# Moving a round's stores, the load of the expert lists and a one-hot comparison in a fused embedding, attention and mixture-of-experts kernel

**Trace summary.** How to read it: one execution, slowest core, us unless ns; L and a number is a source line. 1 busy time by engine, 2 the same in 40 slices (tenths; PEclk the granted TensorE clock), 3 DMA queues, 4 the chain that set the end, 5 groups by cost and what they waited for, 6 DMA issues and landing times.

```text
span 678.3 us, 10697 instructions
## 1 busy us (share of the span) xinstructions
PE 566.7 (84%) x2384; PEld 339.8 (50%) x2385; DVE 293.0 (43%) x867; ACT 165.4 (24%) x430; POOL 253.9 (37%) x232
## 2 busy tenths in 40 slices
PE   0579989279899981589999999999999999999768
PEld 0535757147576660245555555555555555556322
DVE  4747767057585857213322333333233233322222
ACT  0305354035362721011111111111121111111102
POOL 2020332120505056424454454444554444545500
PEclk9889999759998996599999999999999999999969
DMA  8103999910000000329889898999999898983356
GB/s 252 49 16 111 379 277 257 338 49 0 31 15 31 15 31 0 84 92 256 264 265 272 263 262 263 271 275 273 282 283 266 262 263 259 245 231 79 58 180 235
DMA packets 62908, 124.43 MB, mean 183 GB/s; under 512 B 16639, under 2 KB 20735, under 8 KB 62768
## 3 DMA queue, kind: packets, MB, share of 16 engines
q1 hardware_dynamic: 45600, 104.13, 48.0%
q0 software_dynamic: 17296, 20.16, 14.2%
HBM read 103.13 MB, written 38.39 MB: 209 GB/s over the span
## 4 chain that ended last, share of the span: by engine, by line
PE 35%; issue 22%; DMA 20%; DVE 11%; POOL 6%; DVEq 3%; ACT 1%; POOLq 0%; SPq 0%; ACTq 0%
DMA wo_nat<-xn_rows,gidx 14%; PE bank L1228 14%; PE bank L1251 9%; POOL expert_lists L490 4%; PE bank L1215 3%; DVEq L974 3%; PE bank L1267 2%; DMA wq_nat<-xn_rows,gidx 2%; PE bank L1244 2%; PE bank L1026 2%; DMA expert_lists<-list_rec,dest 1%; POOL w_row L479 1%; DVE wkv_nat L1006 1%; DMA y_odd_rows<-ids_row_i,sidx 1%; DVE ids_row_i L788 1%
## 5 line engine op out<-in xcount | busy, mean ns | idle before, releaser
L1228 PE MATMUL bank<-room,wo_nat 128*128 x520 | 179.0, 487 | 1.0 <-ACT wo_nat L643 0.9
L1251 PE MATMUL bank<-room,picked 96*128 x256 | 120.5, 593 | 0.0
L1228 PEld LDWEIGHTS bank<-room,wo_nat 128*128 128x128 f32 x520 | 93.5, 190 | 53.1 <-issue 1.4
L983 DVE SCALAR_TENSOR_TENSOR is_e<-bank,lists,attn 128x192 f32<-128x192 f32 x65 | 27.2, 418 | 157.1 <-ACT attn L649 157.1
L649 ACT ACTIVATE attn<-bank 128x192 f32<-128x192 f32 x65 | 21.5, 331 | 267.4 <-PE bank L1228 267.4
L533 POOL DMA_INDIRECT wo_nat<-xn_rows,gidx x34 | 35.6, 1048 | 84.2 <-DVE wkv_nat L1006 71.1
L490 POOL DMA_INDIRECT expert_lists<-list_rec,dest x48 | 54.1, 1128 | 32.8 <-DVE my_slot L839 20.6
L533 POOL DMA_INDIRECT wq_nat<-xn_rows,gidx x34 | 35.6, 1047 | 78.8 <-DVE gidx L977 44.1
L1251 PEld LDWEIGHTS bank<-room,picked 96*128 96x128 f32 x256 | 44.2, 193 | 30.8 <-issue 30.8
L643 ACT COPY wo_nat<-bank 128x512 f32<-128x512 f32 x66 | 38.7, 586 | 52.4 <-PE bank L1215 48.2
L616 ACT ACTIVATE wq_nat<-bank,negmax 128x128 f32<-128x128 f32 x160 | 45.2, 372 | 15.0 <-DVE negmax L862 14.9
(11 more groups left out here) (241 smaller groups left out, 760.5 us busy)
## 6 DMA issues: line engine op xcount, KB each, us to landing
room<-in_L_ffn_w_gate_dram SPq DMA_DIRECT2D x64, 384.0 KB, 4.3
room<-in_L_ffn_w_up_dram SPq DMA_DIRECT2D x64, 384.0 KB, 7.7
room<-in_L_ffn_w_down_dram SPq DMA_DIRECT2D x64, 384.0 KB, 16.3
xn_rows<-zeros SPq DMA_DIRECT2D x1, 4096.0 KB, 13.9
y_even_rows<-zeros SPq DMA_DIRECT2D x1, 4096.0 KB, 25.2
y_odd_rows<-zeros SPq DMA_DIRECT2D x1, 4096.0 KB, 29.1
out_dram<-wq_nat SPq DMA_DIRECT2D x16, 256.0 KB, 2.0
room<-y_even_rows SPq DMA_DIRECT2D x3, 512.0 KB, 6.3
```

The costliest lines, as they stand in the source:

```text
L1228: last = mm(bank[2 + u][:, 0:2 * I], xgT[u][:, c, :], wgu[:, bass.ds(slot, 1), :, c * I:(c + 1) * I].rearrange("p o w i -> p (o w) i"), st ...
L1251: last = mm(bank[6 + u % 2][:, :], hidT[u % 2][:, c, :], wdn[:, bass.ds(slot, 1), c * D:(c + 1) * D].rearrange("p o n -> p (o n)"), start= ...
```

**Old kernel.**

| | before |
|---|---|
| median of 3 runs | 681.79 us (679.93 to 685.35) |
| profiled execution, its own time | 680.1 us |
| its span | 678.3 us |
| busy: TensorE, VectorE, ScalarE, GpSimd | 84%, 43%, 24%, 37% |
| chain that ended last | TensorE 35%, issue 22%, DMA 20%, VectorE 11%, GpSimd 6% |
| stores of h2 and of xn | 5 and 5, 256 KB each, median 2.0 and 2.1 us to landing |
| one-hot comparison (L963) | starts at 270.62, 2.27 us; four copies (L968) from 273.59, 2.68 us busy |
| first list load (L523, 128 KB) | starts at 278.05, 2.4 us to landing |
| second list load (L405, 960 KB as listed) | starts at 280.49, 5.6 us to landing |
| filler matmuls of TensorE (L1026) after the lists | start at 280.60, 7.27 us |

**Computes.**

```python
W_eff = W.at[token_indices].add(delta_values.reshape(512, 64).T)
h = W_eff[x]                                     # x: (16, 128) token ids, h: (16, 128, 512)
h = h + attention(layernorm(h), w_q, w_k, w_v, w_o)      # 32 heads, 8 key/value heads, no mask, no positions
t = layernorm(h).reshape(-1, 512)
scores = softmax(t @ gate_weight.T)              # 64 experts
topk_w, topk_idx = top_k(scores, 8);  topk_w = topk_w / sum(topk_w)
out = sum over the 8 experts e of a token: topk_w * ((silu(t @ w_gate[e]) * (t @ w_up[e])) @ w_down[e])
return h + out
```

**Patch.** The stores of h2 and xn leave SyncE, where they had a loop of their own, and are issued by ScalarE, within its round, between its copy of h and the exponential of the logits. SyncE takes over the first list load, which was GpSimd's, and both list loads follow each other directly; the first brings four chunks of the lists instead of two. VectorE makes the gather indices of four tiles, instead of two, ahead of the first gate. VectorE's one-hot comparison waits until GpSimd has issued the last scatter of list records; GpSimd no longer waits for these scatters to land.

```diff
@@ SyncE
-            sp.wait_ge(rows_cleared, 32)
-            with sp.Fori(0, ntiles) as n:
-                sp.wait_ge(h2_ready, n * 2 + 2)
-                sp.dma_start(y_even[bass.ts(n, P), :], h2[:, :]).then_inc(h2_stored, 16)
-                sp.wait_ge(xn2_ready, n + 1)
-                sp.dma_start(xn_dram[bass.ts(n, P), :], xn[:, :]).then_inc(rows_stored, 16)
...
+            hold(sp, lists_scattered, ntiles * (16 * TOPK) + 16 * TOPK, held)
+            sp.dma_start(lists[:, 0:4 * E, :].rearrange("p (c e) t -> p c (e t)", e=E), list_rows[:, 0:4, :]
+                         ).then_inc(lists_in, 16)
+            sp.dma_start(lists[:, 4 * E:, :].rearrange("p (c e) t -> p c (e t)", e=E), list_rows[:, 4:, :]
+                         ).then_inc(other_lists_in, 16)
             sp.wait_ge(table_ready, 1)
             for s in range(2):
                 landed(1, s)
 
-            sp.wait_ge(lists_in, 16)
-            sp.dma_start(lists[:, 2 * E:, :].rearrange("p (c e) t -> p c (e t)", e=E), list_rows[:, 2:, :]
-                         ).then_inc(other_lists_in, 16)
@@ GpSimd
             scatter_lists(range(TOPK))
-            lists_done(ntiles)
-
-            pool.dma_start(lists[:, 0:2 * E, :].rearrange("p (c e) t -> p c (e t)", e=E), list_rows[:, 0:2, :]
-                           ).then_inc(lists_in, 16)
+            pool.sem_inc(lists_sent, 1)
@@ ScalarE, in its round
                 transposed_queries(n + 1)
+                act.wait_ge(rows_cleared, 32)
+                hold(act, h2_ready, n * 2 + 2, held)
+                act.dma_start(y_even[bass.ts(n, P), :], h2[:, :]).then_inc(h2_stored, 16)
+                hold(act, xn2_ready, n + 1, held)
+                act.dma_start(xn_dram[bass.ts(n, P), :], xn[:, :]).then_inc(rows_stored, 16)
                 act.wait_ge(lmax_ready, n + 1)
@@ VectorE
+            dve.wait_ge(lists_sent, 1)
             tt(pick[:, :, :], place[:, :].unsqueeze(2).broadcast_to([P, B, P]),
                col[:, 0:P].unsqueeze(1).broadcast_to([P, B, P]), ALU.is_equal).then_inc(places_ready, 1)
...
-            for g in range(2):
+            for g in range(4):
                 gather_rows(column(g), g)
             gate(0, 0)
             dve.wait_ge(other_lists_in, 16)
-            for g in range(2, 4):
-                gather_rows(column(g), g)
```

More of the change, by code:

```diff
@@ L313, in dedup_moe_lm_tower @@
         lists_in = sem("lists_in")
+        lists_sent = sem("lists_sent")
         rows_cleared = sem("rows_cleared")
```

**Estimate beforehand.** The prediction took the kernel, where the change acts, as bound by a chain of dependences and, once, by a queue. 681.8 - 15.2 + 0.5 - 1.5 = 665.6 us; it predicted 665.5 us, between 660 and 672 us.

**Effect.** The kernel now needs 3.1% less time.

The changed kernel takes 661.57 us (median of 4 runs, 658.53 to 671.25), the kernel before 680.86 us (4 runs). The ratio is 0.9689, with a 95% interval of 0.9623 to 0.9756; it leaves out the one disturbed run of 671.25 us, which the median counts. In a second comparison the ratio was 0.9721 (0.9663 to 0.9778): 662.57 against 682.10 us. By the ratios the gain is thus 21.2 us in the first comparison (0.0311 x 680.86) and 19.0 us in the second; the medians lie 19.3 and 19.5 us apart. The profiled execution took 662.53 us, span 661.0 us.

What follows compares the result with a forecast made beforehand.

Steps and rivals of the forecast that it cites:

- The main cause: VectorE's second-round write of h2 waits 19.55 us for a store behind SyncE's loads and clears; ScalarE's queue removes the wait.
- what the stall costs: Token-row gathers on the chain: spacing 52.06 us with the stall, 36.82 us without; all 15.2 us expected back.
- a wait of 2.44 us in the fourth round: VectorE before overwriting h2 in the fourth round: claimed to be the same wait for the store, 2.44 us.
- ScalarE's issues: Between ScalarE's copy of h and the exponential: two 0.33 us issues per round, at most about 1 us, taken as 0.5.
- The feared way to a slower kernel: ScalarE's issue blocked by full transfer engines, 19.19 us in each of the first two rounds: about 700 us; slower chance 0.05.
- The comparison: At the seam: scatter returns from 2.46 to about 1.0 us, but comparison and copies end near 280.7 us; no gain.
- The third and fourth gathers: They no longer wait for second list load and first gate; TensorE's third-tile waits, 1.46 to 2.08 us, go: 1.5 us.

**Why the forecast was right in its cause and too small in its size.**

The forecast was 665.5 us, a gain of 16.3 us from 681.8 us. It came 3 to 5 us short: by the ratios of the runs the gain was 21.2 us in the first comparison and 19.0 us in the second.

**The main cause, confirmed.** The kernel gained because the first round's store of h2 no longer stands in SyncE's queue behind eight experts' loads and a clear of 4 MB. Before, VectorE waited 19.55 us for that store before it could write h2 in the second round; now it waits 1.01 us, and for TensorE. Moving the two stores of a round to ScalarE, and nothing else, took the kernel from 682.33 to 666.28 us (ratio 0.9753), and again from 682.10 to 663.90 us: 16 to 18 us of the 19 to 21. Putting them back, with all the rest of the change kept, gave 680.53 us against 682.33 us (ratio 0.9998) and a wait of 19.66 us.

**It was the place in the queue, not the load of the transfer engines.** With the stores left on SyncE but the clear moved behind the first two, the same bytes moved in the same stretch; the wait fell from 19.55 to 9.66 us and the time by 9.7 us, to 673.02 us. On ScalarE's queue the store was issued 18 us sooner (at 90.13 instead of 108.49 us, since SyncE first had the loads and the clear to issue) and landed 7.6 us after its issue, amid the same loads. The load was felt too, since a store without it lands in 2.0 us, but it was no longer in VectorE's way. The Trainium skill says in DMA: Bandwidth & Descriptors (Queues, rings and completion order) that each transfer engine takes turns between the queues it has work for, a packet at a time. The trace agrees: the store on the second queue took 7.6 us from issue to landing under load, not the 28.1 us that it took behind the others.

**The step that failed: what the stall costs.** The forecast took it from the spacing of GpSimd's gathers of token rows, 52.06 us with the stall and 36.82 us without, and got 15.2 us. It should have read 18.7 us. Under the load these gathers are a poor mark of a round: GpSimd issues the next one only when the list records of the round have landed, and that took 7.5 us from issue in the first round, where it is 2.1 us once the load is gone. So the gather at 97.71 us came late, 8.94 us after the round's last scatter began, where the one at 186.59 us came after 6.62 us and waited for VectorE. VectorE's reduction of the routing ranks followed the late gather after 14.35 us, where it takes 17.21 us behind the gather at 149.77 us and 16.60 us behind that at 186.59 us. By that reduction the stalled round lasts 54.92 us and the one after it 36.21 us: the stall costs 18.7 us, and the change takes 18.74 us off this round. Of the 3.5 us that the forecast missed, 2.86 us (17.21 - 14.35) lie at the late gather and 0.61 us (17.21 - 16.60) at the last one; what made the second difference was not traced. The wait itself went down by 18.54 us (19.55 - 1.01), and both numbers stand in VectorE's rows of the kernel before, the second one round later. The other 0.20 us lie between that write and the next reduction (30.29 and 30.09 us), the lower clock behind the stall included. The forecast also took a wait of 2.44 us in the fourth round for a wait for the store; it was for TensorE, and no term rested on it.

**ScalarE's issues: 0.5 us forecast, nothing found.** The issues, 0.40 and 0.37 us in the first round, run beside ScalarE's own copies (90.13 us is inside the copy from 89.78 us), the idle time ahead of the exponential is 1.29 us as before 1.30 us, and the two undisturbed rounds last 36.18 and 36.20 us, as before 36.21 us. The feared way to a slower kernel, an issue on ScalarE blocked by full transfer engines as SyncE's was for 19.19 us, did not happen: the second round's store was issued on ScalarE in 0.34 us at 126.35 us, while the clear was still under way on SyncE. And on SyncE itself the issue fell to 0.34 us when the clear was no longer ahead of it.

**The comparison: wrong in the mechanism, right in the sum.** The forecast had it start behind the last scatter, shrink the stretched scatter to 1.0 us, and gain nothing because the copies then end last. In fact it still started 0.28 us after VectorE began the last operation on its table, at 253.55 us, ahead of the sixth of eight scatters, which took 2.73 us: GpSimd's bare semaphore increment, written behind the last scatter, took effect before three of them had started. Made to wait in earnest, by a small fill on GpSimd behind the last scatter, the comparison left the scatter at 0.98 us, and the path from the first of these eight scatters to TensorE's filler matmuls stayed as long, 16.04 against 16.21 us (15.98 us before the change). The Trainium skill says in Advanced Engine Details and Errata (Sequencer Loop) that a sequencer puts instructions for its engine into a queue and executes control instructions itself. An increment that is such a control instruction would pass the scatters in the queue, and the rows here agree with that.

**The third and fourth gathers: right.** The forecast gave 1.5 us for TensorE's wait ahead of the third tile. It is gone, and TensorE's first matmuls with the expert's weights start for the third tile 9.17 us after those for the first, where it was 10.91 us: 1.74 us sooner. It was 9.17 us in all four profiled kernels that make four gathers' indices first, and 10.79 to 10.98 us in the four that make two; with the stores alone on ScalarE the wait for these rows was still there, 1.52 us. Against the rest of the kernel this is small: from the third tile's first such matmul to VectorE's last copy of the second loop the profiled executions of eight runs took 336.9 to 342.0 us with the same work, so the total times do not resolve it.

**The sum from the two profiled executions:** 18.74 us for the stalled round, less 1.46 us for other rounds, gives 17.28 us by the last routing. Between there and the third tile's matmuls another 1.58 us come, 18.86 us in all (300.14 to 281.28 us). The rest of the kernel took 1.56 us longer in this one execution, so the spans differ by 17.3 us. The medians of several runs differ by 19.3 and 19.5 us and are the better measure of the whole; the 2 us between are assigned to no stage, and are less than the spread of the second loop. With the forecast's own terms at their measured sizes (18.7 for the stall, 1.7 for the third tile, nothing for ScalarE's issues) the gain would be 20.4 us, within the 19.0 to 21.2 us measured.

**What to carry to other kernels.**

A small store that a later step waits for should not be issued on a queue that has just been filled with bulk transfers: give it another queue, or issue the bulk behind it. Price a stall from the waiting row itself and from a mark on the engine that waits, not from an engine that has waits of its own in the same stretch. The row alone gave 18.54 of 18.74 us here, but 9.89 of 11.27 us where only the clear was moved. And a signal meant to say that queued work of an engine is done has to come from an instruction that runs behind that work; check in the trace that the wait appears.

**What the runs showed of the hardware that was not expected.**

**A DMA issue can last long behind a bulk transfer on its own queue.** SyncE's issue of one 256 KB store lasted 19.19 us behind a clear of 4 MB, 18.76 us when that order was restored, and 0.34 us when the clear came later. ScalarE's issue of such a store, while SyncE's clear was under way, lasted 0.34 us.

**A clock that drops elsewhere.** The granted clock of TensorE in stretches of the kernel before (the columns are the stretch, its length, busy us of five engines, the clock, the DMA share and GB/s):

```profile
118.00:136.00 18.00, 4.42 (x19) 3.18 (x17) 0.00 (x0) 1.43 (x6) 3.92 (x4) 0.71 0.95 329
136.00:150.00 14.00, 9.93 (x44) 7.13 (x45) 7.54 (x25) 3.73 (x10) 3.06 (x4) 0.51 0.11 40
```

And of the changed kernel:

```profile
148.00:185.00 37.00, 33.88 (x200) 24.08 (x199) 26.49 (x80) 17.55 (x54) 11.05 (x11) 0.98 0.07 21
185.00:222.00 37.00, 35.43 (x194) 24.56 (x195) 25.00 (x76) 17.45 (x53) 11.81 (x11) 0.93 0.07 21
```

TensorE did nothing from 126 to 136 us, and in that stretch the granted clock was 0.50, the lower of its two levels (1.2 GHz); it stayed there, at 0.51, until 150 us. Without the stall that stretch is gone, but a round far from any stall fell to 0.93 on average and lasted 37.77 instead of 36.2 us. In the second profiled execution of the changed kernel, and in the two with the stores alone, one or two of the rounds lasted 37.8 us too; the last such round stood at a mean of 0.90 or 0.91 in all three. It is not a matter of the change: with the stores put back on SyncE one round lasted 37.86 us, and with the clear moved two lasted 37.85 and 37.70 us. Why it drops in such rounds, in which TensorE is busy, was not tried.

**A comparison holds up a scatter beside it.** Beside VectorE's 2.27 us comparison of two on-chip operands a scatter of list records took 2.46 us before, 2.73 us in the changed kernel, and 0.98 us when nothing ran beside it. In both slow cases it ended 0.86 us after the comparison (273.75 and 272.89 us; 256.68 and 255.82 us); the comparison itself was no slower (2.29 us with no scatter beside it). The Trainium skill states in SBUF — State Buffer (SBUF: two separate sides) that VectorE and GpSimd share one pair of memory ports, and that a VectorE operation with two inputs in SBUF (against a GpSimd operation that reads SBUF) or a GpSimd operation, whichever starts first, holds it for the whole instruction. The numbers agree with it.
